# The load of an input tile moved from the end to the start of ScalarE's round in the expert stage

## The chip, the cores and the metric

The kernel runs on one core of a Trainium2 chip. The metric is the time of one execution in microseconds (us) on the device; for the kernel before, three runs gave 1795.72, 1796.13 and 1798.85 us, a median of 1796.13 us.

## The reference, cut to what matters

The program is one transformer-like layer on 4 x 1024 tokens of 256 features: a state-space block ("attention" by its names), then a mixture of experts, each with a layer norm and a residual. The change lies in the mixture of experts:

```
def _L0_ffn_ref(hidden_states, gate_w, experts_w1, experts_w2, shared_gate_up, shared_down):
    E, I, K = (64, 176, 6)
    probs = jax.nn.softmax(x @ gate_w.T, axis=-1)
    topk_w, topk_idx = jax.lax.top_k(probs, K)
    topk_w = topk_w / jnp.sum(topk_w, axis=-1, keepdims=True)
    combine = jnp.sum(jax.nn.one_hot(topk_idx, E, dtype=x.dtype) * topk_w[..., None], axis=1)
    h = jax.nn.silu(jnp.einsum('th,eih->tei', x, experts_w1))
    y = jnp.einsum('tei,ehi->teh', h, experts_w2)
    routed_out = jnp.einsum('teh,te->th', y, combine)
    ...
    return (routed_out + shared_out).reshape(orig_shape)
```

Each of the 4096 tokens goes to 6 of 64 experts, so the expert stage does 24576 token rows, each through a 256 x 176 and a 176 x 256 matrix, and weights its result.

## The kernel before, in words

The stages run one after the other: `prepare` and `scan` (the state-space block), `route` and `tables` (who goes where), `experts`, and `combine`. The routing stage writes token rows to a table in HBM, sorted by expert; `experts` reads them back in tiles of 128 rows. There are 228 tiles in this run, taken in 57 turns of a loop whose body is unrolled for four tiles (`WIDE = 4`). A *round* below is one tile's share of that body; its position in the body is q = 0 to 3. The branch of the loop comes after q = 3.

Nothing plans the order: each engine has its own written list, and semaphores tie the lists together. In round n the lists are:

- TensorE (PE): `turn(n+3)` transposes the input tile (tile name p_turn), after that tile's load has landed. `up(n+2)` is the first matmul (p_h), after the copy of the transposed tile and the expert's weights. `turn_hidden(n+1)` transposes the hidden tile (p_ht). `down(n)` is the second matmul (p_y).
- VectorE (DVE): `keep_xT(n+3)` copies the transposed tile out of PSUM (p_xT). `silu(n+2)` follows ScalarE's tanh. `targets(n)` makes the rows to which results go. `pick(n+3)` reads from the input tile's own columns, by two instructions, the target (L1614) and the weight (L1616) of each token; the second one increments the semaphore `weight`, with the short DVE_READ_ACCUMULATOR that ends it.
- ScalarE (ACT): `tanh(n+2)` (L1661, p_th), after p_h. `keep_hT(n+1)` (L1666) copies the hidden tile. L1684 (p_y) scales the result of tile n by its weights. Then come two waits, for `weight` and `turned` of tile n+2, and `load_x(n+6)`: a register load of the page number from a table in SBUF (L1655, TENSOR_LOAD), some register arithmetic, and the issue of the DMA (L1656, 137 KB into the buffer of tile n+2, one of four).
- GpSimd (POOL) scatters the result rows of tile n to HBM by an indirect DMA (L1529).
- SyncE (SP) loads the weights of one expert after the other (L1512 and L1514), four experts ahead.

The waits for `weight` and `turned` guard the buffer: the load of tile n+6 overwrites tile n+2, so `turn(n+2)` and `pick(n+2)` must have read it.
Of the kernel before, what the change touches and what calls it, by code (L numbers as in the profile page):

```python
# [43 lines left out]
def done(n, back=0):  # L44

    return n + 1 + LEAD - back

def wait_alone(eng, sem, value, passed):

    eng.wait_ge(sem, value)
    eng.sem_inc(passed, 1)
# [1402 lines left out]
def experts(nc, once, c, tok, dram, x_rows, y_rows):  # L1460
# [8 lines left out]
    WIDE = 4  # L1469
# [5 lines left out]
    with loop_semaphores(nc, names) as s, ExitStack() as ctx:  # L1475
        def sb(name, shape, dt=F32):
            return ctx.enter_context(nc.sbuf_tensor(name, shape, dt))
# [14 lines left out]
        weight = sb("p5_weight", [128, WIDE, 1])  # L1492
# [10 lines left out]
        def rounds(eng):  # L1503
            return eng.value_load(tok["rounds"][0:1, 0:1], min_val=1, max_val=MAXT // WIDE)

        @block.sync
        def _(sp):
            def load(e):
                freed = sp.value_load(tok["freed"][0:1, bass.ds(e, 1)], min_val=0, max_val=MAXT)
                sp.wait_ge(s["y"], freed + LEAD)  # L1510
                sp.wait_ge(s["w_loaded"], 32 * e + LEAD)
                sp.dma_start(w1[:, bass.ds(e % WB, 1), :].rearrange("p a b -> p (a b)"),  # L1512
                             dram["w1"][bass.ds(e, 1)].rearrange("a p b -> (a p) b")).then_inc(s["w_loaded"], 16)
                sp.dma_start(w2[:, bass.ds(e % WB, 1), :].rearrange("p a b -> p (a b)"),  # L1514
                             dram["w2"][bass.ds(e, 1)].rearrange("a p b -> (a p) b")).then_inc(s["w_loaded"], 16)

            with sp.Fori(0, WB) as e:
                load(e)

            with sp.Fori(WB, NE) as e:  # L1520
                load(e)
            sp.wait_ge(s["w_loaded"], 32 * NE + LEAD)
# [128 lines left out]
        @block.scalar  # L1651
        def _(act):
            def load_x(n, q):

                page = act.value_load(tok["page"][0:1, bass.ds(n, 1)], min_val=0, max_val=PAGES * PAGE // 128 - 1)  # L1655
                act.dma_start(xe[:, q], pages[bass.ds(page, 1)].rearrange("a p r -> (a p) r")).then_inc(s[f"x_loaded{q}"], 16)  # L1656

            def tanh(n, q):
                act.wait_ge(s["h"], done(n))
                act.wait_ge(s["silu"], done(n, 2))  # L1660
                nc.scalar.activation(th[:, q % 2], ps_h[q % 2][:, 0:EI], ACT.Tanh, scale=0.5).then_inc(s["tanh"], 1)  # L1661

            def keep_hT(n, q):
                act.wait_ge(s["h_turned"], done(n))
                act.wait_ge(s["y"], done(n, 2))
                nc.scalar.activation(hT[:, q % 2], ps_t[q % 2][0:EK, 0:2 * TILE], ACT.Copy).then_inc(s["hT"], 1)  # L1666

            for n in range(WIDE):
                load_x(n, n)
            tanh(0, 0)  # L1670
            for n in range(2):
                act.wait_ge(s["weight"], done(n))
                act.wait_ge(s["turned"], done(n))
                load_x(n + WIDE, n)
            tanh(1, 1)
            keep_hT(0, 0)
            with act.Fori(0, rounds(act)) as it:
                for q in range(WIDE):
                    n = WIDE * it + q
                    tanh(n + 2, (q + 2) % WIDE)  # L1680
                    keep_hT(n + 1, (q + 1) % WIDE)
                    act.wait_ge(s["y"], done(n))
                    act.wait_ge(y_scattered[q], 16 * it + 16)
                    nc.scalar.activation(ys[:, q], ps_y[q % 2][:, 0:H], ACT.Identity, scale=weight[:, q]).then_inc(s["y_kept"], 1)  # L1684
                    act.wait_ge(s["weight"], done(n + 2))
                    act.wait_ge(s["turned"], done(n + 2))
                    load_x(n + 2 + WIDE, (q + 2) % WIDE)
            n_rounds = rounds(act)
            for q in range(WIDE):
                wait_alone(act, s[f"x_loaded{q}"], 16 * n_rounds + 16 + (16 if q < 2 else 0) + LEAD, s["act_passed"])  # L1690
# [226 lines left out]
```

## Time and profile before

| | us |
|---|---|
| median of three runs | 1796.13 |
| the profiled execution's own time | 1804.54 |
| its span in the trace | 1802.7 |
| PE busy in the span | 1468.6 (81%) |
| DVE busy | 1178.7 (65%) |
| ACT busy | 789.1 (44%) |
| POOL busy | 655.5 (36%) |

In the timeline, a row has the start in us from the start of the span, the duration in us, the engine, the line, the operation, its tiles, how many instructions are merged, and in brackets the idle time of the engine before it and who ended it. The expert stage lies between 1129 and 1681 us of the span.

### The profile page before, as it was taken

How to read it: one execution, taken by the hardware profiler on the slowest of the kernel's cores; microseconds unless marked ns; L12 is line 12 of the kernel's file. 1: busy time of each engine (PE TensorE's matmuls, PEld its weight loads, DVE VectorE, ACT ScalarE, POOL GpSimd, SP SyncE). 2: the span in 40 equal slices, each digit the busy share in tenths (PEclk: the TensorE clock that was granted, in tenths of full speed). 3: DMA queues.
4: the chain of work that ended last, by engine and by line, in shares of the span. 5: the costliest groups of instructions: out<-in, count | busy, mean ns of one | idle time of the engine just before them, and what ended most of it. 6: DMA issues, size and time to landing. Idle time of an engine off the chain costs nothing. (4 is left out here: it accounts for less than half of the span.)

```text
span 1802.7 us, 42551 instructions
## 1 busy us (share of the span) xinstructions
PE 1468.6 (81%) x11754; PEld 1128.5 (63%) x11755; DVE 1178.7 (65%) x4493; ACT 789.1 (44%) x2166; POOL 655.5 (36%) x680
## 2 busy tenths in 40 slices
PE   4759999999999999955867740788888988889797
PEld 3547777777677777733444520677777777777686
DVE  3348998989989889847788852455555555555222
ACT  3536666665666565522323110344444444444111
POOL 5221322223222233202677775344333444443100
PEclk9969999999999899866978875899999999999899
DMA  4122222332223322201232332545445555554585
GB/s 131 46 94 95 93 93 93 118 114 93 93 93 122 110 93 93 94 25 56 87 127 100 109 110 84 166 152 160 154 149 161 155 165 157 159 155 136 205 295 201
DMA packets 103877, 222.55 MB, mean 123 GB/s; under 512 B 18706, under 2 KB 62356, under 8 KB 103828
## 3 DMA queue, kind: packets, MB, share of 16 engines
q1 hardware_dynamic: 47056, 127.15, 21.9%
q0 software_dynamic: 20352, 57.37, 8.4%
q10 hardware_dynamic: 36420, 37.44, 7.7%
q8 instruction: 23, 0.38, 0.1%
q14 instruction: 26, 0.21, 0.0%
HBM read 97.51 MB, written 124.39 MB: 123 GB/s over the span
## 5 line engine op out<-in xcount | busy, mean ns | idle before, releaser
L1529 POOL DMA_INDIRECT y_rows<-p_y,p_to x228 | 218.6, 959 | 329.6 <-ACT p_y L1684 293.6
L1579 PE MATMUL p_y<-p_w,p_hT 88*128 x912 | 235.5, 380 | 0.0
L1561 PE MATMUL p_h<-p_w,p_xT 128*128 x920 | 192.2, 332 | 50.1 <-DVE p_xT L1608 25.8
L1324 POOL DMA_INDIRECT x_rows<-row,scatter_to x192 | 189.4, 986 | 100.0 <-issue 56.5
L1661 ACT ACTIVATE p_th<-p_h 128x176 f32<-128x176 f32 x230 | 72.9, 317 | 331.8 <-PE p_h L1561 318.9
L1632 DVE SCALAR_TENSOR_TENSOR p_h<-p_th,p_h 128x176 f32<-128x176 f32 x230 | 77.7, 338 | 201.5 <-ACT p_th L1661 200.9
L704 POOL TENSOR_TENSOR small<-small,c_minus_half 128x1 f32<-128x1 f32 x32 | 17.6, 550 | 498.5 <-DVE small L823 498.5
L1561 PEld LDWEIGHTS p_h<-p_w,p_xT 128*128 128x128 f32 x920 | 138.6, 191 | 82.6 <-issue 79.1
L640 ACT ACTIVATE xbd<-xdt 32x128 f32<-32x128 f32 x512 | 157.1, 307 | 68.1 <-DVE xdt L770 62.5
L1579 PEld LDWEIGHTS p_y<-p_w,p_hT 88*128 88x128 f32 x912 | 155.4, 190 | 12.5
L724 DVE SCALAR_TENSOR_TENSOR acc<-xw,c_conv_w,acc 128x128 f32<-128x128 f32 x480 | 146.8, 356 | 22.5 <-ACT acc L609 17.9
L698 POOL TENSOR_TENSOR v<-r_dAp,c_until 128x512 f32<-128x512 f32 x128 | 149.1, 1194 | 0.0
L1549 PE MATMUL p_turn<-c_ident,p_xe 128*128 128x128 f32 x462 | 92.3, 281 | 52.1 <-DMA p_xe<-x_rows 51.8
L1684 ACT ACTIVATE p_y<-p_y,p_weight 128x256 f32<-128x256 f32 x228 | 107.9, 473 | 44.5 <-PE p_y L1579 41.0
L500 PE MATMUL ring<-v,c_later 128*128 128x512 f32 x256 | 124.7, 611 | 0.4 <-DVE v L785 0.4
L1608 DVE COPY p_xT<-p_turn 128x256 f32<-128x256 f32 x231 | 97.7, 423 | 31.3 <-PE p_turn L1549 19.0
L1549 PEld LDWEIGHTS p_turn<-c_ident,p_xe 128*128 128x128 f32 x462 | 62.1, 143 | 89.1 <-DMA p_xe<-x_rows 71.1
L785 DVE TENSOR_TENSOR v<-ring,cbm 128x512 f32<-128x512 f32 x128 | 85.7, 689 | 25.6 <-ACT ring L631 21.2
L1734 PE MATMUL p_total<-p_y,c_ident 128*128 128x256 f32 x384 | 89.4, 383 | 0.0
L1571 PE MATMUL p_ht<-c_ident,p_h 128*88 128x128 f32 x458 | 87.9, 274 | 0.0
L1666 ACT ACTIVATE p_hT<-p_ht 88x256 f32<-88x256 f32 x229 | 85.6, 374 | 0.3
L631 ACT ACTIVATE ring<-ring 128x512 f32<-128x512 f32 x128 | 73.8, 609 | 19.7 <-PE ring L500 19.6
(252 smaller groups left out, 3042.4 us busy)
## 6 DMA issues: line engine op xcount, KB each, us to landing
x_rows<-fill SPq DMA_DIRECT2D x128, 479.5 KB, 5.1
p_xe<-x_rows ACTq DMA_DIRECT2D x234, 137.0 KB, 2.2
p_y<-y_rows SPq DMA_DIRECT2D x32, 768.0 KB, 5.6
p_w<-in_w SPq DMA_DIRECT2D x128, 176.0 KB
p_x<-in_x SPq DMA_DIRECT2D x16, 512.0 KB, 3.8
xin<-in_x SPq DMA_DIRECT2D x32, 128.0 KB, 2.1
out<-p_res ACTq DMA_DIRECT2D x8, 512.0 KB, 3.2
y_rows<-p_y,p_to POOLq DMA_INDIRECT x228, 2.4
```

Of the source, the lines that this page charges most:

```text
L500: nc.tensor.matmul(ring[ch % 2][:], c["later"][:], v[:, q, ch].rearrange("p a b -> p (a b)"), start=True, stop=True).then_inc(s[f"d{ch}"], 1)
L640: last = nc.scalar.activation(xbd[CH * h:CH * h + CH, q, ch, :, P * h:P * h + P], src, ACT.Copy)
L698: last = nc.gpsimd.tensor_tensor(v[:, q, ch], dA[:, :, None].to_broadcast([128, HG, CH]), c["until32"][:, None, :].to_broadcast([128, HG, ...
L724: last = nc.vector.scalar_tensor_tensor(acc[:, b], xw[:, q, b, :, k:k + HALF], c["conv_w"][:, b, k:k + 1], acc[:, b], ALU.mult, ALU.add)
L1324: nc.gpsimd.indirect_dma_start(tok["x_rows"], bass.IndirectOffsetOnAxis(ap=tok["scatter_to"][:, r, t, k:k + 1], axis=0), tok["row"][:, r, ...
L1529: pool.indirect_dma_start(y_rows, bass.IndirectOffsetOnAxis(ap=to[:, q], axis=0), ys[:, q], None)\
L1549: last = nc.tensor.transpose(ps_x[q % 2][:, k * TILE:(k + 1) * TILE], xe[:, q, k * 128:(k + 1) * 128], c["ident"][:])
L1561: last = nc.tensor.matmul(ps_h[q % 2][:, 0:EI], xT[:, q % 2, k * TILE:(k + 1) * TILE], w1[:, bass.ds(buffer, 1), k * EI:(k + 1) * EI].rear ...
L1579: last = nc.tensor.matmul(ps_y[q % 2][:, 0:H], hT[:, q % 2, k * TILE:(k + 1) * TILE], w2[:, bass.ds(buffer, 1), k * H:(k + 1) * H].rearran ...
L1608: nc.vector.tensor_copy(xT[:, q % 2], ps_x[q % 2][:, 0:KH * TILE]).then_inc(s["xT"], 1)
L1684: nc.scalar.activation(ys[:, q], ps_y[q % 2][:, 0:H], ACT.Identity, scale=weight[:, q]).then_inc(s["y_kept"], 1)
L1734: last = nc.tensor.matmul(total[g % 4][:, t], c["ident"][:], yg[:, n % WIDE, k, :], start=False, stop=(k == TOPK - 1))
```

## The change

The two waits and the load move from the end of ScalarE's round to its start. The indices stay as they are.

```
             with act.Fori(0, rounds(act)) as it:
                 for q in range(WIDE):
                     n = WIDE * it + q
+                    act.wait_ge(s["weight"], done(n + 2))
+                    act.wait_ge(s["turned"], done(n + 2))
+                    load_x(n + 2 + WIDE, (q + 2) % WIDE)
                     tanh(n + 2, (q + 2) % WIDE)
                     keep_hT(n + 1, (q + 1) % WIDE)
                     act.wait_ge(s["y"], done(n))
                     act.wait_ge(y_scattered[q], 16 * it + 16)
                     nc.scalar.activation(ys[:, q], ps_y[q % 2][:, 0:H], ACT.Identity, scale=weight[:, q]).then_inc(s["y_kept"], 1)
-                    act.wait_ge(s["weight"], done(n + 2))
-                    act.wait_ge(s["turned"], done(n + 2))
-                    load_x(n + 2 + WIDE, (q + 2) % WIDE)
```

## Rows read from the trace of the kernel before

**Rows 1.** The page: its span, and busy time by engine (us, share, instructions).

```profile
span 1802.7 us, 42551 instructions
...
PE 1468.6 (81%) x11754; PEld 1128.5 (63%) x11755; DVE 1178.7 (65%) x4493; ACT 789.1 (44%) x2166; POOL 655.5 (36%) x680
```

**Rows 2.** Stretch of the expert loop: length, busy us by engine, PEclk, DMA share, GB/s.

```profile
1142.00:1678.00 536.00, 476.35 (x2711) 390.04 (x2709) 295.78 (x1803) 237.39 (x678) 216.52 (x226) 1.00 0.51 155
```

**Rows 3.** Waits in that stretch: who waited for whom, us in total, times, longest.

```profile
ACT p_th L1661 <- PE p_h L1561: 241.8, 211, 2.6
DVE p_h L1632 <- ACT p_th L1661: 198.9, 221, 2.0
...
PE p_h L1561 <- DVE p_xT L1608: 25.8, 34, 0.9
...
ACT p_th L1661 <- DVE p_picked L1616: 12.9, 15, 1.0
PE p_turn L1549 <- DMA p_xe<-x_rows: 11.4, 30, 0.6
```

**Rows 4.** Timeline, ScalarE: the first and the last tanh of the loop.

```profile
1140.38 0.32 ACT L1661 ACTIVATE p_th<-p_h 128x176 f32<-128x176 f32 x1 [0.98 <-PE p_h L1561]
...
1679.17 0.32 ACT L1661 ACTIVATE p_th<-p_h 128x176 f32<-128x176 f32 x1 [0.84 <-PE p_h L1561]
```

**Rows 5.** Timeline, ScalarE: one round at 1403.63, and the tanh of a q = 0 round.

```profile
1403.63 0.32 ACT L1661 ACTIVATE p_th<-p_h 128x176 f32<-128x176 f32 x1 [1.11 <-PE p_h L1561]
...
1404.71 0.47 ACT L1684 ACTIVATE p_y<-p_y,p_weight 128x256 f32<-128x256 f32 x1 [0.49 <-PE p_y L1579]
...
1405.52 0.34 ACTq L1656 DMA_DIRECT2D p_xe<-x_rows  x1
1406.02 0.32 ACT L1661 ACTIVATE p_th<-p_h 128x176 f32<-128x176 f32 x1 [0.84 <-PE p_h L1561]
...
1408.27 0.32 ACT L1661 ACTIVATE p_th<-p_h 128x176 f32<-128x176 f32 x1 [1.18 <-PE p_h L1561]
```

**Rows 6.** Timeline, VectorE: silu and the end of pick, in the same two rounds.

```profile
1403.97 0.34 DVE L1632 SCALAR_TENSOR_TENSOR p_h<-p_th,p_h 128x176 f32<-128x176 f32 x1 [1.00 <-ACT p_th L1661]
...
1404.83 0.08 DVE L1616 DVE_READ_ACCUMULATOR p_picked<-p_xe,expert 128x1 f32 x1
...
1408.71 0.34 DVE L1632 SCALAR_TENSOR_TENSOR p_h<-p_th,p_h 128x176 f32<-128x176 f32 x1 [0.64 <-ACT p_th L1661]
...
1409.78 0.08 DVE L1616 DVE_READ_ACCUMULATOR p_picked<-p_xe,expert 128x1 f32 x1
```

**Rows 7.** Lines of ScalarE's sequencer, 1140:1680: count, ns min/median/max, first and last start.

```profile
L1686 ACTq EVENT_SEMAPHORE  x227: 17/17/17, 1141.5 to 1677.9; - x114
...
L1655 ACTq TENSOR_LOAD <-page x227: 273/278/504, 1141.6 to 1678.0; - x114
...
L1659 ACTq ALU_OP  x171: 35/35/35, 1142.7 to 1679.0; - x171
...
L1660 ACTq ALU_OP  x57: 35/35/42, 1140.3 to 1672.8; - x57
```

**Rows 8.** Timeline: a load, and the transpose of its tile, copy and matmul behind it.

```profile
1407.41 0.35 ACTq L1656 DMA_DIRECT2D p_xe<-x_rows  x1
...
1410.86 0.44 PE L1549 MATMUL p_turn<-c_ident,p_xe 128*128 128x128 f32 x2
...
1411.45 0.42 DVE L1608 COPY p_xT<-p_turn 128x256 f32<-128x256 f32 x1
...
1412.01 0.86 PE L1561 MATMUL p_h<-p_w,p_xT 128*128 x4 [0.71 <-DVE p_xT L1608]
```

**Rows 9.** A stretch at a lower granted clock (columns as in Rows 2), and two PE rows.

```profile
1348.00:1350.00 2.00, 2.00 (x7) 1.52 (x6) 0.90 (x7) 0.70 (x2) 0.00 (x0) 0.50 0.05 18
...
1346.92 1.18 PE L1561 MATMUL p_h<-p_w,p_xT 128*128 x4 [0.89 <-DVE p_xT L1608]
...
1350.45 0.90 PE L1561 MATMUL p_h<-p_w,p_xT 128*128 x4
```

More of the change, by code:

```diff
@@ L1679, in _ @@
                     n = WIDE * it + q
+                    act.wait_ge(s["weight"], done(n + 2))
+                    act.wait_ge(s["turned"], done(n + 2))
+                    load_x(n + 2 + WIDE, (q + 2) % WIDE)
                     tanh(n + 2, (q + 2) % WIDE)
@@ L1684, in _ @@
                     nc.scalar.activation(ys[:, q], ps_y[q % 2][:, 0:H], ACT.Identity, scale=weight[:, q]).then_inc(s["y_kept"], 1)
-                    act.wait_ge(s["weight"], done(n + 2))
-                    act.wait_ge(s["turned"], done(n + 2))
-                    load_x(n + 2 + WIDE, (q + 2) % WIDE)
             n_rounds = rounds(act)
```

## The prediction

> **What bounds the kernel now.** I read the page first: TensorE is busy for 81% of a span of 1802.7 us, no other engine for more than 65% [rows 1]. That is a mean over stages, so the second view is the stretch in which the loop with the change runs. There TensorE is busy for 476.35 of 536 us at a granted clock of 1.00, VectorE for 295.78, ScalarE for 237.39, GpSimd for 216.52, and the DMA engines for half of the time [rows 2]. TensorE leads, but it is not saturated. The length of a round comes from the first and the last tanh of the loop [rows 4]: 1679.17 - 1140.38 = 538.8 us for 227 steps, 2.374 us each, of which TensorE works 476.35 / 536 x 2.374 = 2.11.
>
> The third view, the waits, says where the rest goes [rows 3]. ScalarE's tanh waits for the first matmul, VectorE's silu for the tanh, and TensorE now and then for an input tile (11.4 us over 30 times) and then for the copy of the tile that came late (25.8 us over 34). One row misleads: "p_th <- p_picked, 12.9 us". In this kernel ScalarE waits at the end of round n for `pick(n+2)`, which VectorE ended a whole round earlier; the view shows the last increment of that semaphore, which belongs to a later tile. The fourth view, the timeline, proves it: the scaling of the result (L1684) starts at 1404.71, and the wait behind it and the load's register work are passed at once, because the DMA is issued at 1405.52 [rows 5], while a pick is still running until 1404.83 + 0.08 = 1404.91 [rows 6]; the distance of 0.81 us from L1684 to the issue is made up of the sequencer's instructions alone.
>
> **What the move does to the order.** ScalarE's list is a circle, so its order stays tanh, copy, scaling, load, tanh. What changes is the tile. Before, the load between the scaling of tile n-1 and `tanh(n+2)` was that of tile n+5 and needed `pick(n+1)`. Now it is that of tile n+6 and needs `pick(n+2)`, and VectorE does `pick(n+2)` in the same round as `silu(n+1)`, behind it. This closes a ring: `tanh(m)` lets `silu(m)` go; VectorE then does targets and `pick(m+1)`; that lets ScalarE's load go; and only when its whole sequence is through can the sequencer reach `tanh(m+1)`. No buffer decouples it, since each tile's pick comes behind the silu of the tile before. The old kernel had a whole round of slack there.
>
> **The ring, step by step.** (a) From the start of tanh to the end of the pick behind it: 1403.63 to 1404.91, 1.28 us [rows 5, 6]. In one round of four (q = 0) VectorE has additional register work: 1408.27 to 1409.78 + 0.08 = 1409.86, 1.59 us. (b) The semaphore from VectorE to a waiting ScalarE sequencer, which the trace does not show. From below: silu starts at 1403.97, 0.02 us after the tanh ended. From above: a matmul starts at 1412.01, 0.14 us after the copy it needs ended at 1411.87 [rows 8]. It can't be negative. I take 0.04, near the first, because both are engines of the same sort. (c) From the passed wait to the start of the next tanh: in the row it is 1404.71 to 1406.02, 1.31 us, with the page number's load (278 ns at the median of 227), arithmetic and the issue (0.34) in it [rows 5, 7]. One thing becomes cheaper: in three rounds of four the register for the count of tile n+2 is made by an ALU_OP behind the load, at the tanh's wait (171 times), and not again at the load's waits. The new first user of it is the wait ahead of the load, so this step leaves the ring. From the end of the issue (1405.86) to the tanh are 0.16 us, about half of which goes with it; I take 0.07, with bounds of 0 and 0.16, so 1.24 us. At q = 0 the trace has an ALU_OP of another line there (57 times), which I expect to stay: 1.31.
>
> Four rounds: 3 x 1.28 + 1.59 + 4 x 0.04 + 3 x 1.24 + 1.31 = 10.62 us, 2.655 each. Over 227 steps that is 602.7 us against 538.8: **63.9 us more**.
>
> The Trainium skill has a price for the load of the page number that speaks even more against the change. "DMA: Bandwidth & Descriptors", in Latency and other measured facts, gives a register load a floor of about 600 ns. With it step (c) would be 0.32 us longer, and the time 73 us above my sum. The rows contradict it (273 to 504 ns [rows 7]), and the measurement decides.
>
> **What lies beside the ring.** The waits for late input tiles go: a load is issued a round earlier, and `turn` of that tile comes three rounds behind. I don't subtract their 11.4 + 25.8 us, since they are part of the old 2.374 and the new round doesn't contain them. The loop's branch on ScalarE costs 0.35 us now: from the end of the issue to the tanh it is 0.51 us there (1407.76 to 1408.27 [rows 5, 8]) against 0.16. In the new order it runs while the sequencer would wait for pick. TensorE needs 2.11 us of the 2.66; ScalarE reaches the scaling 1.08 us behind the tanh even in the row where it waited for a matmul [rows 5], ahead of the pick's 1.28; GpSimd works for 216.52 / 536 of the time. All three then wait for the ring. The wait for `turned` is met earlier than that for `weight`, because `keep_xT`, which needs the same transpose, stands ahead of pick in VectorE's list. The weights' loads on SyncE get more time. The first six loads, ahead of the loop, and the other stages are untouched.
>
> The profiled execution took 1804.54 us, 8.4 more than the median of 1796.13. Its own sum is 1868.4; carried to the median, the prediction is **1860 us**.
>
> **Rivals.** First, *the clock falls* (slower still). With rounds of 2.66 us TensorE rests about 0.55 us in each. In the old trace TensorE had idled 0.89 us behind a late tile when the granted clock dropped to 0.50 (1.2 GHz) [rows 9]; from p_h to p_h that round took 1350.45 - 1346.92 = 3.53 us. If one round of four ran so, 57 x (3.53 - 2.66) = 50 us are added: 1910. Against it: the loop's mean of 1.00 [rows 2] leaves no room for many drops, although TensorE waited 30 times for a late tile, and the new rests are shorter than that one. The Trainium skill, "TensorE: Matmul & The Clock Gate", HAM oscillation, describes kernels whose short idles between groups of matmuls make the clock swing; the trace agrees in this one drop, which ended by itself.
>
> Second, *the other side*: pick is done whenever ScalarE reaches the wait, and what remains is that input tiles are never late. Then the 11.4 + 25.8 = 37 us of TensorE's waits go: 1759. The point that decides is the ring against the old round: it would have to be under 2.37 us, so step (c) under 0.98 in place of 1.24 to 1.31. For it: its two longest instructions sum up to only 0.62. Against it: the 0.81 us from the passed wait to the issue were spent with nothing left to wait for, so the small instructions between cost real time; and pick ended 0.20 us after the scaling had started, in a round in which the scaling was late itself.
>
> Third, *nothing happens*: ScalarE's circle is the same, so the move is a mere rotation, and the earlier issue wins nothing since most loads landed in time. 1796. Against it stands the index: the load before `tanh(n+2)` is another tile's.
>
> **How the numbers follow.** The ring has a chance of 0.82, the clock 0.07, the other side 0.05, nothing 0.06. Within the ring, the semaphore at its bounds moves the sum by -5 and +23 us, the ALU_OP by +12 (no saving) and -15, and rounds that are late for another reason can only add. The extremes together are unlikely; I take 1846 to 1886. That leaves out nothing of the likely ring, and both the clock's case and the other signs, which hold 0.18. With 0.2% (3.6 us) as about what a measurement of this kernel can tell from no change, faster has 0.05, the same 0.06, slower 0.89.
>
> **What would show it.** In the changed kernel's trace: tanh starts 2.55 us apart and 2.9 in one round of four, with hardly any scatter; the idle time before tanh is put down to p_picked in nearly all rounds, now rightly; the DMA is issued some 0.85 us after the end of pick; TensorE's waits for p_xe in the loop are near nothing; its busy share there falls from 89% to about 79%; the time outside of the loop is the same. The prediction is wrong if the DMA is issued before the pick of its buffer's tile, or so soon behind it that the tanh waits for the matmul again, if rounds differ from each other as now, or if the clock drops in many of them.

## The result, and the profile after

The changed kernel takes 1854.34 us (median of four runs, 1853.72 to 1859.8) against 1795.93 us: a ratio of 1.033, with an interval of 1.0307 to 1.0353, which is 55 to 63 us more. 1860 us (range 1846 to 1886) had been forecast. The profiled execution took 1854.33 us.

The page has a longer span with the same work [rows 1]:

```profile
span 1852.5 us, 42494 instructions
...
PE 1518.1 (82%) x11754; PEld 1123.5 (61%) x11755; DVE 1175.7 (63%) x4493; ACT 764.0 (41%) x2166; POOL 655.6 (35%) x680
```

The first and the last tanh of the loop, on ScalarE's timeline (start, duration, idle time before and who ended it) [rows 4]:

```profile
1135.67 0.32 ACT L1661 ACTIVATE p_th<-p_h 128x176 f32<-128x176 f32 x1 [1.61 <-PE p_h L1561]
...
1729.72 0.32 ACT L1661 ACTIVATE p_th<-p_h 128x176 f32<-128x176 f32 x1 [1.56 <-issue]
```

That is 594.05 us for 227 steps, 2.617 us each, where it was 538.8 and 2.374: 55.3 us more in this loop, nearly all of the 58 that the whole kernel lost. Ahead of the loop the execution was 4.7 us faster than the one profiled before; in the experiments this stretch varies by 9 us from run to run.

One turn of the ring in that kernel, first on ScalarE's timeline [rows 5]:

```profile
1405.34 0.32 ACT L1661 ACTIVATE p_th<-p_h 128x176 f32<-128x176 f32 x1 [1.56 <-issue]
1405.55 0.37 ACT L1666 ACTIVATE p_hT<-p_ht 88x256 f32<-88x256 f32 x1
1405.81 0.47 ACT L1687 ACTIVATE p_y<-p_y,p_weight 128x256 f32<-128x256 f32 x1
1407.40 0.35 ACTq L1656 DMA_DIRECT2D p_xe<-x_rows  x1
1407.88 0.32 ACT L1661 ACTIVATE p_th<-p_h 128x176 f32<-128x176 f32 x1 [1.59 <-PE p_turn L1549]
```

and silu and the end of pick in the same rounds, on VectorE's [rows 6]:

```profile
1405.69 0.34 DVE L1632 SCALAR_TENSOR_TENSOR p_h<-p_th,p_h 128x176 f32<-128x176 f32 x1 [1.23 <-ACT p_th L1661]
...
1406.54 0.08 DVE L1616 DVE_READ_ACCUMULATOR p_picked<-p_xe,expert 128x1 f32 x1
...
1408.32 0.34 DVE L1632 SCALAR_TENSOR_TENSOR p_h<-p_th,p_h 128x176 f32<-128x176 f32 x1 [0.93 <-ACT p_th L1661]
...
1409.39 0.08 DVE L1616 DVE_READ_ACCUMULATOR p_picked<-p_xe,expert 128x1 f32 x1
```

The tanh at 1405.34 lets silu start at 1405.69; pick is over at 1406.62; 0.78 us later ScalarE issues the load, and at 1407.88 it starts the next tanh. It had begun the scaling of the result (L1687) at 1405.81 and then stood still. The next turn goes 1407.88, 1408.32, 1409.47. In between, 1.28 and 1.59 us from tanh to the end of pick are what they were before; new is that the tanh follows behind the end of pick by 1.26 us, and by nearly the same in every round. Over the whole loop the tanh starts 2.50, 2.50 and 2.54 us apart in the mean in three rounds of four and 2.91 in the q = 0 round, with little scatter (2.50 to 2.59, and 2.90 to 3.16); in the kernel before the distances ran from 1.77 to 3.78.

The waits in the loop, 1142 to 1738 us (who waited for whom, us, times, longest) [rows 3]:

```profile
ACT p_th L1661 <- issue: 289.7, 171, 2.0
DVE p_h L1632 <- ACT p_th L1661: 261.5, 226, 1.3
ACT p_th L1661 <- PE p_turn L1549: 86.3, 54, 1.6
...
PEld p_ht L1571 <- DVE p_h L1632: 71.5, 169, 0.7
...
PE p_h L1561 <- DMA p_w<-in_w: 7.5, 15, 0.6
```

TensorE's wait for input tiles and the one for the copy behind them have no row any more. ScalarE's idle time in front of the tanh has grown from 254.7 us (241.8 + 12.9) to 376.0, and the names of its releasers are of no use: "issue", and a transpose that was over long before. Both are explained below.

### The profile page after: what moved, and what is told of

It reads as the page before. It is cut to its first block and busy times, and to the rows that moved or that the text cites. A ratio compares the mean times of both kernels' runs of the same rounds, so it can differ in the third digit from the quotient of the medians.

```text
span 1852.5 us, 42494 instructions
## 1 busy us (share of the span) xinstructions
PE 1518.1 (82%) x11754; PEld 1123.5 (61%) x11755; DVE 1175.7 (63%) x4493; ACT 764.0 (41%) x2166; POOL 655.6 (35%) x680
## 5 line engine op out<-in xcount | busy, mean ns | idle before, releaser
L1579 PE MATMUL p_y<-p_w,p_hT 88*128 x912 | 249.0, 395 | 0.0
L1561 PE MATMUL p_h<-p_w,p_xT 128*128 x920 | 199.0, 339 | 32.4 <-issue 20.1
L1571 PE MATMUL p_ht<-c_ident,p_h 128*88 128x128 f32 x458 | 94.1, 287 | 27.5 <-DVE p_h L1632 22.9
L1687 ACT ACTIVATE p_y<-p_y,p_weight 128x256 f32<-128x256 f32 x228 | 106.5, 467 | 0.0
L1549 PEld LDWEIGHTS p_turn<-c_ident,p_xe 128*128 128x128 f32 x462 | 66.1, 143 | 62.8 <-DMA p_xe<-x_rows 40.0
L1571 PEld LDWEIGHTS p_ht<-c_ident,p_h 128*88 128x88 f32 x458 | 42.5, 123 | 74.0 <-DVE p_h L1632 72.3
```

What stands on the lines that cost most here:

```text
L1549: last = nc.tensor.transpose(ps_x[q % 2][:, k * TILE:(k + 1) * TILE], xe[:, q, k * 128:(k + 1) * 128], c["ident"][:])
L1561: last = nc.tensor.matmul(ps_h[q % 2][:, 0:EI], xT[:, q % 2, k * TILE:(k + 1) * TILE], w1[:, bass.ds(buffer, 1), k * EI:(k + 1) * EI].rear ...
L1571: last = nc.tensor.transpose(ps_t[q % 2][0:EK, k * TILE:(k + 1) * TILE], hh[:, q % 2, k * EK:(k + 1) * EK], c["ident"][:])
L1579: last = nc.tensor.matmul(ps_y[q % 2][:, 0:H], hT[:, q % 2, k * TILE:(k + 1) * TILE], w2[:, bass.ds(buffer, 1), k * H:(k + 1) * H].rearran ...
```

## The experiments

The theory: pick, load with its lookup, tanh and silu form a ring, and its length sets the round. Rivals: the place of a load in front of the tanh costs in itself; or a load that is issued a round earlier collides with other transfers. All times are medians, with the ratio to the kernel before on the same chip and its interval. The changed kernel was timed beside the first measurement only, so differences from it in us go across chips, on which the kernel before took 1793.01 to 1799.92 us.

**One tile back.** The load stays at the start of the round, for the tile before (and ahead of the loop there is one load less, to match).

```
-                    act.wait_ge(s["weight"], done(n + 2))
-                    act.wait_ge(s["turned"], done(n + 2))
-                    load_x(n + 2 + WIDE, (q + 2) % WIDE)
+                    act.wait_ge(s["weight"], done(n + 1))
+                    act.wait_ge(s["turned"], done(n + 1))
+                    load_x(n + 1 + WIDE, (q + 1) % WIDE)
```

> The load and its waits stay at the start of ScalarE's round, but for tile n+5 in place of n+6, so they wait for the pick of tile n+1, a round older. Ring theory (the loss is the loop pick, load, tanh, silu, pick): the ring is cut, the order is that of the kernel before, and the time goes back to 1796 us, 1790 to 1802, with tanh 2.37 us apart. Rival, place (a load in front of the tanh, behind the loop's branch, costs in itself): 1840 to 1860. Rival, earlier traffic (a load issued a round earlier collides with other transfers): 1796 as well, so this run does not tell it from the ring.

1801.51 us, 1.0022 (0.9992 to 1.0053). The place in the code costs nothing; the index does. This is the rotation that the change looks like and is not.

**The waits alone.** They stand in front of the tanh, and the load is issued where it was before.

```
 for q in range(WIDE):
     n = WIDE * it + q
+    act.wait_ge(s["weight"], done(n + 2))
+    act.wait_ge(s["turned"], done(n + 2))
     tanh(n + 2, (q + 2) % WIDE)
     ...
-    act.wait_ge(s["weight"], done(n + 2))
-    act.wait_ge(s["turned"], done(n + 2))
     load_x(n + 2 + WIDE, (q + 2) % WIDE)
```

> The two waits stand at the start of the round, as in the changed kernel, but the load stays at its end, as before. Ring theory: pick to tanh without the load's sequence is about 0.15 us, a ring of 1.28 + 0.03 + 0.15 = 1.46 us, under the old 2.37, so 1796 us, 1790 to 1805. Rival, the wait alone (having to meet the newest pick ahead of the tanh is what costs, whatever follows it): 1840 to 1860. Rival, earlier traffic: 1796 too.

1783.64 us, 0.9932 (0.9908 to 0.9956): not slower, even 12 us faster, below what I expected. So the wait for the newest pick is no loss without the load's sequence behind it. The gain goes with fewer waits for late input tiles in its profile, against 25.8 and 11.4 us [rows 3]:

```profile
PE p_h L1561 <- DVE p_xT L1608: 10.7, 14, 0.9
PE p_turn L1549 <- DMA p_xe<-x_rows: 8.0, 20, 1.0
```

Without the waits between them, the load is issued 0.75 us after the scaling has started (1405.80 to 1406.55 in one round of its trace), where it was 0.81 us [rows 5]. Whether that is why the tiles are less late is not tested.

**The lookup ahead of the waits.** The change's order is kept, and the load is still a round early; only the register load of the page and its arithmetic (`look_up`, a function of its own) leave the ring.

```
+                    page = look_up(n + 2 + WIDE)
                     act.wait_ge(s["weight"], done(n + 2))
                     act.wait_ge(s["turned"], done(n + 2))
-                    load_x(n + 2 + WIDE, (q + 2) % WIDE)
+                    load_x(n + 2 + WIDE, (q + 2) % WIDE, page)
```

> The changed kernel with the register load of the page number, and its arithmetic, ahead of the two waits; the DMA's issue stays behind them. Ring theory: the lookup's 0.275 + 0.152 + 0.018 us and the gaps between them, about 0.53, leave the ring; 2.617 - 0.53 = 2.08 us is under what the other engines allow, so something else bounds the round: 1760 to 1800 us, below 1796 if input tiles that are never late are worth something. Rival, earlier traffic (the load is still issued a round earlier, even earlier than in the changed kernel): 1850 to 1860. Rival, place: 1840 to 1860.

1735.37 us, 0.9668 (0.962 to 0.9716): 119 us less than the changed kernel, by moving a lookup. Neither rival allows that. It is below the range that I had given. Its timeline of ScalarE shows the shorter ring at work:

```profile
1405.47 0.32 ACT L1664 ACTIVATE p_th<-p_h 128x176 f32<-128x176 f32 x1 [1.04 <-DVE p_picked L1616]
...
1406.92 0.34 ACTq L1659 DMA_DIRECT2D p_xe<-x_rows  x1
1407.36 0.32 ACT L1664 ACTIVATE p_th<-p_h 128x176 f32<-128x176 f32 x1 [0.94 <-DVE p_picked L1616]
```

and VectorE's has the silu and the end of pick between:

```profile
1405.82 0.34 DVE L1632 SCALAR_TENSOR_TENSOR p_h<-p_th,p_h 128x176 f32<-128x176 f32 x1 [0.52 <-ACT p_th L1664]
...
1406.68 0.08 DVE L1616 DVE_READ_ACCUMULATOR p_picked<-p_xe,expert 128x1 f32 x1
```

From the end of pick (1406.76) it is now 0.16 us to the issue and 0.60 to the tanh, where it was 0.78 and 1.26; from tanh to pick it is 1.29 as ever, and the round is 1.89 us. Over the loop it is (1609.24 - 1135.76) / 227 = 2.086 us in the mean: 1.89 in two rounds of four, 2.23 in the q = 0 round, and 2.34 in the round with the loop's branch, which the ring no longer sets. That the mean equals the 2.08 that was worked out is chance in part, since the way from pick to tanh lost 0.66 us and not 0.53.

**Two lookups.** The other direction: the changed kernel with the line of the lookup doubled.

```
                 page = act.value_load(tok["page"][0:1, bass.ds(n, 1)], min_val=0, max_val=PAGES * PAGE // 128 - 1)
+                page = act.value_load(tok["page"][0:1, bass.ds(n, 1)], min_val=0, max_val=PAGES * PAGE // 128 - 1)
```

> The changed kernel with the register load of the page number done twice, one after the other, behind the waits; the second one's result is used. Ring theory: the ring grows by 0.275 + 0.152 + 0.018 us and three gaps of 0.03, about 0.535, in each of 227 rounds: 121 us more, 1970 to 1980. Rivals (earlier traffic, place): ScalarE has 60% of idle time in the loop, so up to 10 us more, 1854 to 1865.

1975.13 us, 1.1011 (1.0963 to 1.1059): 120.8 us more than the changed kernel, where 121 had been expected. The second lookup's rows (columns as in [rows 7]):

```profile
L1656 ACTq TENSOR_LOAD <-page x226: 273/276/289, 1139.8 to 1843.8; - x113
L1656 ACTq FUSED_REGOPS  x226: 152/152/152, 1140.1 to 1844.1; - x113
L1656 ACTq SEQ_ASSERT  x226: 18/18/18, 1140.3 to 1844.3; - x113
```

The first and the last tanh of its loop, on ScalarE's timeline:

```profile
1137.50 0.32 ACT L1662 ACTIVATE p_th<-p_h 128x176 f32<-128x176 f32 x1 [2.33 <-PE p_h L1561]
...
1847.98 0.32 ACT L1662 ACTIVATE p_th<-p_h 128x176 f32<-128x176 f32 x1 [2.10 <-issue]
```

710.5 / 227 = 3.130 us a round: the three instructions sum up to 0.446 us, and with the gaps between them each round grew by 0.513. In the loop that is 116.4 us; the other 4 of the 120.8 lie outside of it or between the chips, so an agreement to 1 us is partly luck.

**Pick ahead of silu.** The ring is cut on VectorE; ScalarE's list is that of the changed kernel, lookup and all.

```
                     keep_xT(n + 3, (q + 3) % WIDE)
+                    dve.wait_ge(s["targets"], done(n - 1))
+                    pick(n + 3, (q + 3) % WIDE)
                     silu(n + 2, (q + 2) % WIDE)
                     targets(n, q, it)
-                    pick(n + 3, (q + 3) % WIDE)
```

> The changed kernel, with VectorE's pick of tile n+3 moved ahead of silu of tile n+2 (and one wait on VectorE's own counter, for a buffer). ScalarE's list is untouched: the load with its lookup still stands between the waits and the tanh. Ring theory: pick no longer follows the tanh, so the ring is cut at its other end and the load waits for nothing; what bounds the round then is ScalarE's circle or TensorE, 1.9 us, and 2.2 at the loop's branch: 1735 to 1775 us. Rivals (place of the load in front of the tanh, earlier traffic): they are as in the changed kernel, so 1845 to 1860.

1735.91 us, 0.9665 (0.9623 to 0.9708). The whole sequence still stands in front of the tanh, and now nearly nothing is left of what it cost in the ring. Its waits:

```profile
ACT p_th L1662 <- DVE p_picked L1616: 211.2, 216, 1.4
...
DVE p_h L1632 <- ACT p_th L1662: 131.9, 226, 1.0
...
PE p_h L1561 <- issue: 3.7, 17, 0.4
```

What bounds the loop now shows in a stretch of it (columns as in [rows 2]):

```profile
1142.00:1600.00 458.00, 449.57 (x2658) 385.71 (x2658) 284.39 (x1773) 231.12 (x664) 210.93 (x220) 1.00 0.58 179
```

TensorE is busy for 449.57 of 458 us, 98% by the modelled spans, where it was 476.35 of 536, 89%, in the kernel before. There is little left for ScalarE's order to win.

**The same move without the change**, as a control:

> A control: the kernel before (load at the end of ScalarE's round), with VectorE's pick moved ahead of silu as in the run that has it in the changed kernel. Ring theory: there is no ring to cut here, the load waits for a pick that has long been done, and the loads are issued as late as before: 1793 to 1799 us, no change. Rival (the gain of that move lay in VectorE's own order, not in the ring): 1735 to 1770 us.

1798.95 us, 0.9989 (0.9971 to 1.0007). The order on VectorE has no worth of its own; it counts only where there is a ring to cut. The two runs with pick ahead differ by the change alone, so without the ring the change is a gain of 3.2% (0.9665 against 0.9989).

**Two lookups without the change**, the second control:

> The second control: the kernel before with the lookup done twice. Ring theory: the extra 0.53 us lies on ScalarE's circle, not in the ring; the circle grows from about 1.98 to 2.5 us, and to 2.85 in the round with the branch, against the old mean of 2.374: about 2.6 a round, 40 to 70 us more, 1835 to 1865, where the changed kernel paid 121. If the cost of a lookup were the same wherever it stands: 1910 to 1920.

1830.11 us, 1.0178 (1.014 to 1.0215): 30 us more, a quarter of what the same line costs in the ring. I had expected 40 to 70. Part of the second lookup runs while the tanh waits for its matmul anyway: that wait fell from 241.8 us in 211 rounds [rows 3] to 149.5 us in 110 in its trace.

**The load behind the tanh.**

```
-                    act.wait_ge(s["weight"], done(n + 2))
-                    act.wait_ge(s["turned"], done(n + 2))
-                    load_x(n + 2 + WIDE, (q + 2) % WIDE)
                     tanh(n + 2, (q + 2) % WIDE)
+                    act.wait_ge(s["weight"], done(n + 2))
+                    act.wait_ge(s["turned"], done(n + 2))
+                    load_x(n + 2 + WIDE, (q + 2) % WIDE)
                     keep_hT(n + 1, (q + 1) % WIDE)
```

> The waits and the load, with its lookup, stand behind tanh(n+2) in place of ahead of it; the tile is the changed kernel's. Ring theory: tanh(n+2) no longer waits for the load, so the ring is open, and pick(n+2) is over by then: 1730 to 1775 us. Rival, earlier traffic: the load is issued only 0.3 us later than in the changed kernel, so 1845 to 1860. Against me: the copy of the hidden tile now stands behind 1 us of the load's sequence, which could make TensorE's second matmul late; then 1796 to 1820.

1768.63 us, 0.9847 (0.9807 to 0.9888).

**The load behind the copy.** The same three lines stand behind `keep_hT`:

```
                     keep_hT(n + 1, (q + 1) % WIDE)
+                    act.wait_ge(s["weight"], done(n + 2))
+                    act.wait_ge(s["turned"], done(n + 2))
+                    load_x(n + 2 + WIDE, (q + 2) % WIDE)
                     act.wait_ge(s["y"], done(n))
```

> The waits and the load stand behind the copy of the hidden tile, ahead of the scaling of the result. Ring theory: as the run with the load behind the tanh, 1730 to 1775 us, and nothing of ScalarE that TensorE needs at once stands behind the load. Rival, earlier traffic: 1845 to 1860.

1745.5 us, 0.9709 (0.9667 to 0.975). Both are in the expected range: a load a round early is a gain once the ring is open. With the copy of the hidden tile behind the load, in place of ahead of it, the kernel takes 23 us more.

**Lookup and pick both ahead**, the edits of the third and the fifth experiment in one kernel.

> The changed kernel with both: the lookup ahead of the waits, and pick ahead of silu on VectorE. Ring theory: with the lookup ahead alone, the short ring of 1.28 + 0.60 = 1.89 us is still as long as TensorE's 1.90 in three rounds of four, and the branch and the fourth round's extra work on VectorE take 2.2 to 2.3 in the others; with the ring gone the fourth round gains up to 0.2 us: 1720 to 1737 us against 1735 without this. If TensorE or ScalarE bound all rounds already: 1735.

1728.68 us, 0.9631 (0.9589 to 0.9673), the fastest of all: 64 us under the kernel before, 126 under the changed one. Whether it is better than either edit alone (7 us) the intervals do not settle.

## Why the prediction was right, and where it was not

**The ring was the cause**, as forecast. Shortened by the lookup it gave back 119 us, lengthened by the same lookup it took 121, and cut at either end it was gone. The place of the load, the waits by themselves and the earlier traffic are ruled out as its cause. With pick ahead the same list of ScalarE takes 1735.91 us, so the ring costs some 118 us; the earlier loads are worth 57 (1735.91 against 1793.01 on that chip); 118 less 57 is 61, near the loss of 58 that was measured.

**Step (a)**, 1.28 and 1.59 us, was exact. **Steps (b) and (c)** came out at 2.617 - 1.3575 = 1.26 us in the mean, and I had 2.655 - 1.3575 = 1.30. That is the mis-sized term: 0.038 us in 227 rounds are the 8.6 us between 63.9 and 55.3. That the total is off by less, 5.7 us, is chance: the execution profiled before was 8.4 us above its median, and part of that lay ahead of the loop. These rows of ScalarE's sequencer, 1405.5 to 1407.2 and 1406.2 to 1407.2, show what I had overlooked (columns as in [rows 7]):

```profile
L1681 ACTq EVENT_SEMAPHORE  x1: 17/17/17, 1405.9 to 1405.9; - x1
```

```profile
L1655 ACTq FUSED_REGOPS  x2: 51/102/152, 1406.7 to 1407.0; - x2
L1655 ACTq TENSOR_LOAD <-page x1: 275/275/275, 1406.7 to 1406.7; - x1
```

The stand-alone wait (L1681) is the one for `turned`, and it was passed at 1405.9, 0.7 us ahead of the end of pick. The wait for `weight` is attached to the register operation behind it, at 1406.7. I had started step (c) at the first of the two, so one short step of the sequencer, 0.06 us in the kernel before, was in my sum that lies outside of the ring. In the changed kernel the register operation starts 0.03 us after the end of pick in every round, where I had 0.04 for step (b), and the tanh 1.22 us after that in the mean, where I had 1.26 for step (c).

**The ALU_OP** moved as forecast: away from the tanh's wait, to the load's (L1680), except in the q = 0 round, where the one on L1660 stays. From the end of the issue to the tanh it is now 0.10 us in three rounds of four, and 0.13 at q = 0; I had expected to be left with 0.09 in the three.

```profile
L1680 ACTq ALU_OP  x169: 35/41/41, 1141.5 to 1727.4; - x169
...
L1660 ACTq ALU_OP  x56: 41/41/41, 1146.3 to 1721.7; - x56
```

**The lookup's price** comes from the second lookup, 0.513 us a round in the ring; the run with the lookup ahead agrees in direction, but there the ring no longer sets every round. The Trainium skill's floor of about 600 ns for a register load ("DMA: Bandwidth & Descriptors", Latency and other measured facts) does not hold here: 273 to 504 ns in the kernel before [rows 7] and 273 to 289 ns for the second lookup.

**Late input tiles** are gone, as forecast. I had priced them at 37 us in the second rival, if nothing stood against it; with the ring cut the earlier loads are worth those 57 us. The ground of the third rival, that an earlier issue wins nothing, was wrong as well. What I had counted were TensorE's waits for the tile and for the copy behind it. In the same view of the kernel before I had overlooked the wait of the weight loads for the same transposes, which has no row in the changed kernel:

```profile
PEld p_turn L1549 <- DMA p_xe<-x_rows: 30.5, 51, 1.0
```

By it 51 transposes waited for their tile, up to 1.0 us, and not 30. Another row of that view falls to 3.7 us in the run with pick ahead. It stands here for the kernel before and then for the changed one, which waits for no input tile and has it too, so it does not stand for late tiles alone:

```profile
PE p_h L1561 <- issue: 18.2, 34, 0.8
```

```profile
PE p_h L1561 <- issue: 20.1, 41, 0.5
```

How the 57 us divide among these waits is not shown.

**The clock** stayed: the loop's stretch (columns as in [rows 2]) has 0.99.

```profile
1142.00:1738.00 596.00, 530.60 (x2695) 388.21 (x2694) 291.91 (x1807) 212.65 (x676) 216.63 (x226) 0.99 0.47 139
```

This stretch ends 8 us behind the last tanh. From the first tanh to the last the granted clock is 1.00, and TensorE is busy for 536.27 of 594.05 us, 90%.

**Two signs were read wrong.** The others came close: the tanh 2.50 to 2.54 and 2.91 us apart (2.55 and 2.9 forecast), the issue 0.78 us behind pick in the rows above (0.85), and no wait for p_xe. But I had expected TensorE's busy share to fall from 89% to 79%; the row says 530.60 / 596 = 89%, although it does the same work in more time. Its timeline tells why:

```profile
1402.66 0.86 PE L1561 MATMUL p_h<-p_w,p_xT 128*128 x4
1403.58 0.42 PE L1571 MATMUL p_ht<-c_ident,p_h 128*88 128x128 f32 x2
1403.84 1.12 PE L1579 MATMUL p_y<-p_w,p_hT 88*128 x4
```

In the kernel before, p_ht followed p_h without a rest:

```profile
1406.71 0.86 PE L1561 MATMUL p_h<-p_w,p_xT 128*128 x4
...
1407.40 0.38 PE L1571 MATMUL p_ht<-c_ident,p_h 128*88 128x128 f32 x2
...
1407.62 1.03 PE L1579 MATMUL p_y<-p_w,p_hT 88*128 x4
```

There the modelled spans overlap (p_h ends at 1407.57, p_ht starts at 1407.40), and such time counts once. In the changed kernel's round above p_ht begins 0.06 us after p_h has ended, and p_y is spread from 1.03 to 1.12 us. So it is in about half of the rounds: p_ht begins behind the end of p_h in 127 of the 227 rounds, and in none of the kernel before. Over the loop the modelled spans of the four steps are 23 us longer in sum and overlap by 33 us less, which makes up the 57 us by which the busy time rose (479.1 to 536.3). The weight loads (PEld, 388.21 us against 390.04 [rows 2]) show that the work is the same. And I had expected the idle time of the tanh to be put down to p_picked. The tanh itself waits for the matmul and silu; the wait for pick belongs to a sequencer instruction further ahead, so the view falls back to "issue", or to the last increment of the other semaphore, that of the transposes. In the run with pick ahead it does name p_picked, 216 times, although the load there was issued before that pick had ended.

## What to carry to other kernels

Before moving a load up in an engine's list, follow the semaphore that it waits for to the instruction that gives it, and see whether that instruction itself waits for what stands behind the load: if so, the whole sequence of the load (here 1.2 us, of which the DMA's issue is 0.35) is in the round's ring, and one round of slack in the index can be worth more than the earlier transfer. What needs no wait, like the lookup of an address, belongs ahead of the wait. The rest of the ring can be cut as well on the other engine, by giving the semaphore earlier.

## What the runs showed that I had not expected

A lookup of one number from SBUF to a register costs ScalarE's list 0.513 us in the ring and 0.13 us a round (30 us in 227) outside of it. The semaphore's way from VectorE to a waiting sequencer is short: 0.03 us from the end of pick (1406.62) to the start of the register operation that held the wait (1406.66). And earlier loads, for input tiles whose waits on TensorE had added up to 37 us, gained 57 us once the ring was cut; the difference is not explained.
